# The first chunk's attention heads and reciprocals are loaded two steps sooner, its projection starts one batch sooner

## The diff under test

SP now issues `load_att(0)`, `load_rec(0, 0)` and the load of `wp_c` in the loop at step 4, behind `store_rows(5)`, and `load_rec(0, 1)` directly behind `store_recips(5)`, ahead of the stores of step 6. POOL multiplies groups 0 and 1 of chunk 0 between the tables of steps 6 and 7, and groups 2 and 3 after the tables of step 7. The projections stand ahead of batches 2 to 5 in place of 3 to 6, the roots ahead of units 14 and 20 in place of 17 and 22. `bp_c` is loaded ahead of `store_recips(6)` and has a semaphore of its own. `heads_in(1)` and `recips_in(1)` stand ahead of `store_pair(7, 0)`.

```diff
-PROJ_AT = [3, 4, 5, 6]
-ROOTS_AT = [17, 22]
+PROJ_AT = [2, 3, 4, 5]
+ROOTS_AT = [14, 20]
 ...
             for it in range(1, STEPS - 2):
                 ...
                 store_rows(it + 1)
+                if it == GROUPS:
+                    for n in range(2):
+                        sp.wait_ge(att_stored[n], 16 * GROUPS)
+                    sp.wait_ge(recs_out, 16 * GROUPS)
+                    load_att(0)
+                    load_rec(0, 0)
+                    sp.dma_start(wp_c[:, :, :], ...).then_inc(c_wp, 16)
             load_pair(STEPS - 1, 1)
             store_pair(STEPS - 3, 1)
             store_recips(STEPS - 3)
-            for n in range(2):
-                sp.wait_ge(att_stored[n], 16 * GROUPS)
-            sp.wait_ge(recs_out, 16 * GROUPS)
-            load_att(0)
-            load_rec(0, 0)
-            sp.dma_start(wp_c[:, :, :], ...).then_inc(c_wp, 16)
+            sp.wait_ge(c_mul, 2)
+            load_rec(0, 1)
             store_pair(STEPS - 2, 0)
             store_rows(STEPS - 1)
             store_pair(STEPS - 2, 1)
-            sp.wait_ge(c_mul, 2)
-            load_rec(0, 1)
-            store_recips(STEPS - 2)
             sp.wait_ge(b_pv, (STEPS - 1) * NS)
             sp.wait_ge(b_max, STEPS * NM)
+            sp.dma_start(bp_c[:, :], bp).then_inc(c_bp, 16)
+            store_recips(STEPS - 2)
             sp.wait_ge(b_rows, 32 * STEPS)
-            sp.dma_start(bp_c[:, :], bp).then_inc(c_wp, 16)
             ...
-            store_pair(STEPS - 1, 0)
             heads_in(1)
             recips_in(1)
+            store_pair(STEPS - 1, 0)
             store_pair(STEPS - 1, 1)
 ...
             for it in range(2, STEPS):
                 tables(it)
-            normalise_heads(0)
+                if it == STEPS - 2:
+                    normalise_heads(0, range(0, 2))
+            normalise_heads(0, range(2, GROUPS))
 ...
-            dve.wait_ge(c_wp, 32)
+            dve.wait_ge(c_bp, 16)
 ...
-                    pe.wait_ge(c_wp, 32)
+                    pe.wait_ge(c_wp, 16)
```

More of the change, by code:

```diff
@@ L471, in build @@
         c_wp = sem("c_wp")
+        c_bp = sem("c_bp")
         c_sraw = [sem(f"c_sraw{n}") for n in range(2)]
@@ L644, in _ @@
                 sp.wait_ge(v_stored[s], 16 * CHUNKS)
[L645 to L655, removed]
             rec_chunks = rec_d.rearrange("(b g) h (c n) -> b c g h n", b=B, c=HALVES)
@@ L667, in load_att @@
                 sp.dma_start(att_c[:, :, :], att_d[c].rearrange("g p n -> p g n")).then_inc(c_att, 16)
-            for n in range(2):
-                sp.wait_ge(att_stored[n], 16 * GROUPS)
-            sp.wait_ge(recs_out, 16 * GROUPS)
-            load_att(0)
-            load_rec(0, 0)
-            sp.dma_start(wp_c[:, :, :], wp.rearrange("(d p) n -> p d n", p=P)).then_inc(c_wp, 16)
+            for it in range(1, STEPS - 2):
+                load_pair(it + 1, 1)
+                store_pair(it - 1, 1)
+                store_recips(it - 1)
+                load_pair(it + 2, 0)
+                store_pair(it, 0)
+                store_rows(it + 1)
+                if it == GROUPS:
[4 more added lines that the diff above has]
+                    load_rec(0, 0)
+                    sp.dma_start(wp_c[:, :, :], wp.rearrange("(d p) n -> p d n", p=P)
+                                 ).then_inc(c_wp, 16)
+            load_pair(STEPS - 1, 1)
+            store_pair(STEPS - 3, 1)
+            store_recips(STEPS - 3)
+            sp.wait_ge(c_mul, 2)
+            load_rec(0, 1)
+            out_chunks = out.rearrange("b (h t p) n -> (b h) p t n", h=HALVES, p=P)
             store_pair(STEPS - 2, 0)
@@ L854, in _, with normalise_heads @@
             pool.wait_ge(b_rows_init, 2)
[L855 to L860, removed]
+            def normalise_heads(c, groups=range(GROUPS)):
+                for g in groups:
                     if g == 0:
@@ L866, in normalise_heads @@
                                        ).then_inc(c_mul, 1)
-            normalise_heads(0)
+            for it in range(2, STEPS):
+                tables(it)
+                if it == STEPS - 2:
+                    normalise_heads(0, range(0, 2))
+            normalise_heads(0, range(2, GROUPS))
             for k in range(2):
```

## The computation

```
x = x + layernorm(attention(layernorm(x)))          # eps 1e-5
x = x + layernorm(experts(layernorm(x)))

attention(x): q, k, v = split(x @ w_qkv + b_qkv)    # (512, 1536)
              s = q k^T / 32 + alibi, causal        # per head, 1024 x 1024
              softmax(s) v, then @ w_proj + b_proj  # (512, 512)
experts(x):   gate scores = sigmoid(x @ gate_w.T); two best of 8 by score + bias
              routed: rows scaled by their score, silu(x w1) * (x w3) @ w2 in bf16
              shared: silu(x @ sw1.T) * (x @ sw3.T) @ sw2.T
```

## Baseline

| | us |
|---|---|
| median of 3 runs (872.83 to 880.83) | 876.15 |
| the profiled execution's own time | 875.72 |
| its span, first to last instruction | 873.5 |
| PE busy in the span | 768.8 (88%) |
| DVE / ACT / POOL busy | 475.0 / 380.3 / 238.4 |
| mean granted clock of the PE | 0.948 |

### One profiled run, no edit

One profiled execution on the slowest core, in us unless ns is written; L12 is line 12 of the kernel. 1 busy time (PEld: TensorE's weight loads), 2 busy tenths in 40 slices (PEclk: granted clock), 3 DMA queues, 4 the chain that ended last, 5 costly groups with the idle time before them and its releaser, 6 DMA issues. The chain is left out here.

```text
span 873.5 us, 13974 instructions
## 1 busy us (share of the span) xinstructions
PE 768.8 (88%) x4674; PEld 490.3 (56%) x4674; DVE 475.0 (54%) x1161; ACT 380.3 (44%) x714; POOL 238.4 (27%) x202
## 2 busy tenths in 40 slices
PE   4999999839999999999999797869697759999975
PEld 3878776625555555555554343355555547777743
DVE  5634536825666666666665025374737334744166
ACT  5221211015666666666666438144545534444111
POOL 3800004414333232333331102134341450000472
PEclk9999999958999999999999899889899889999988
DMA  9999958281445444444444503342641326994265
GB/s 296 249 282 285 338 198 259 98 194 27 106 105 117 100 115 111 109 98 100 98 99 137 163 1 110 117 144 92 217 157 55 116 72 147 309 252 121 92 221 206
DMA packets 108257, 133.44 MB, mean 153 GB/s; under 512 B 51296, under 2 KB 70368, under 8 KB 107168
## 3 DMA queue, kind: packets, MB, share of 16 engines
q1 hardware_dynamic: 86208, 106.84, 43.2%
q0 software_dynamic: 15728, 19.73, 10.2%
q10 hardware_dynamic: 6256, 6.03, 2.1%
HBM read 84.53 MB, written 50.59 MB: 155 GB/s over the span
## 5 line engine op out<-in xcount | busy, mean ns | idle before, releaser
L1166 DVE CUSTOM_DVE_ANT_0 ps<-ps,alibi 128x1024 f32<-128x1024 f32 (+7 forms) x256 | 191.6, 776 | 117.6 <-PE ps L1568 93.3
L970 ACT ACTIVATE probs<-ps,key_bias 128x512 f32<-128x512 f32 (+3 forms) x384 | 193.6, 582 | 134.4 <-PE ps L1637 89.4
L826 POOL TENSOR_SCALAR alibi<-rel_b,slp 128x1024 f32<-128x1024 f32 x32 | 91.2, 2849 | 258.7 <-DVE rowmax L1166 167.8
L1568 PE MATMUL ps<-k_st,q_st 96*128 96x512 f32 (+3 forms) x384 | 131.7, 399 | 19.8 <-DMA k_st<-qk_split 12.3
L1653 PE MATMUL ps<-probs,v_st 128*32 128x512 f32 (+3 forms) x768 | 145.7, 498 | 0.9 <-ACT probs L970 0.6
L1653 PE MATMUL ps<-probs,ones 128*32 128x512 f32 (+3 forms) x768 | 145.7, 498 | 0.0
L1568 PEld LDWEIGHTS ps<-k_st,q_st 96*128 96x128 f32 x384 | 64.8, 194 | 79.9 <-DVE rowmax L1166 48.0
L1630 PE MATMUL ps<-q_st,k_st 98*128 98x512 f32 (+3 forms) x384 | 105.3, 363 | 3.2 <-ACT probs L970 2.7
L1630 PEld LDWEIGHTS ps<-q_st,k_st 98*128 98x128 f32 x384 | 66.3, 193 | 20.0 <-ACT probs L970 9.7
L1653 PEld LDWEIGHTS ps<-probs,v_st 128*32 128x32 f32 x768 | 38.7, 110 | 68.8 <-issue 30.7
L1777 PE MATMUL ps<-xsT,w13r 128*128 128x256 bf16 (+1 forms) x552 | 67.4, 280 | 9.8 <-DMA xsT<-rows_by_expert 9.7
(11 more groups left out here) (181 smaller groups left out, 1184.2 us busy)
## 6 DMA issues: line engine op xcount, KB each, us to landing
qk_split<-qk_out SPq DMA_DIRECT2D x32, 512.0 KB, 8.6
q_st<-qk_split SPq DMA_DIRECT2D x48, 256.0 KB, 4.5
k_st<-qk_split SPq DMA_DIRECT2D x48, 256.0 KB, 6.2
results_by_tile<-ro ACTq DMA_DIRECT2D x23, 256.0 KB, 2.9
w13r<-in_w POOLq DMA_DIRECT2D x16, 352.0 KB, 33.7
x_a<-in_x SPq DMA_DIRECT2D x4, 1024.0 KB, 8.1
v_rows<-v_out SPq DMA_DIRECT2D x16, 256.0 KB, 3.9
v_st<-v_rows SPq DMA_DIRECT2D x16, 256.0 KB, 5.9
```

The lines of the kernel that those rows point to most:

```text
L826: pool.tensor_scalar(alibi[h % 2][:, :], rel_b[:, :], slp[:, it % GROUPS, h:h + 1], None, ALU.mult).then_inc(b_alibi, 1)
L970: act.activation(probs[:, v % 4, e, 0:width], ps[:, score_bank(v, e), 0:width], ACT.Exp, bias=key_bias[it % 2][:, 2 * pair + e, j - 4 * qc ...
L1166: dve.tensor_tensor_reduce(scores, scores, alibi[h % 2][:, S - width:S], 1.0, -3e38, ALU.add, ALU.max, rowmax[:, h, i:i + 1]).then_inc(b_m ...
L1568: last = pe.matmul(ps[:, max_bank(u) + c // 512, 0:w], q_st[it % 2][0:96, h, i * P:(i + 1) * P], k_st[it % 2][0:96, h, c:c + w], start=Tru ...
```

## Timing with the edit

The kernel now needs 0.92% less time.

| | before | changed |
|---|---|---|
| median of 10 runs each, us | 876.23 (872.83 to 880.83) | 868.24 (867.02 to 870.47) |
| the profiled execution's own time | 875.72 | 867.77 |
| mean granted clock of the PE | 0.948 | 0.953 |

The ratio is 0.9908, with a 95% interval of 0.9881 to 0.9935: 8.1 us less, between 5.7 and 10.4. The forecast was 863.5 in a range of 859 to 869. So the time lies in the range and the direction is right, but a third of the 12.3 us is missing. By the prediction's own classes this is the one within 1%, which had a chance of 0.20, and not the one under 867.4, which had 0.76.

What follows compares the result with a forecast made beforehand. The PE bounds stage B, standing still in two places in step 7 where POOL's multiplications come late. Against 875.72 us, 5.59 + 2.50 + 3.95 + 2.04 - 1.0 - 0.8 = 12.3 gave a forecast of 863.5, range 859 to 869.

Steps and rivals of the forecast that it cites:

- the one within 1%: Outcome class: time within about 1% (8.8 us) of no change; chance 0.20.
- the one under 867.4: Outcome class: faster by more than about 1% (8.8 us); chance 0.76.
- First stall and its clock: Step 7, ahead of the first projection: PE's wait for POOL goes, gain 5.59; slow clock behind it goes, 2.50.
- Second stall and its clock: Start of stage C: PE's wait for POOL's chunk 1 goes, gain 3.95; slow clock in its projection, 2.04.
- The roots: ACT's second root may wait while DVE's normalisations meet POOL's multiplications; loss 1.0, between -4.0 and +1.0.
- what the moved loads collide with: Step 5: k rows for step 6's maxima land late behind the moved loads; loss 0.8, bounds 0 and 8.9.
- the upper bound: Step 6's k rows land at 419.7, later by wp_c's whole 9.4: stall 6.4 plus 2.5 of clock, loss 8.9.
- Rival 1: Second root waits 2.5 us, PE enters stage C slow: roots lose 4.0, the 2.04 is gone; 868.5, chance 0.14.
- Rival 2: Heads of step 6 land late by the upper bound; 871.5, chance 0.07.
- Rivals 3 and 4: 3: moved loads starve step 6's maxima, 878.8, chance 0.04. 4: first wait isn't POOL's and stays, 875.7, chance 0.05.

Runs made afterwards that it cites:

- the run with the heads' order alone: The kernel before with only heads_in(1) and recips_in(1) moved ahead of store_pair(7, 0); median 873.04 us, ratio 0.9965.

## Review

### Why the prediction was right, and where it was off

**Right.** Each mechanism was there. *First stall and its clock*: no gap, 3.14 us. The prediction leaves out that the PE also waited there for `bp_c` (`c_wp` of 32). In the kernel before that landed 3.4 behind its issue at 492.26, at 495.7; POOL was done 1.2 later, and in all four profiles with this code the PE starts 0.10 or 0.11 behind POOL's end, although the row of the run with the heads' order alone names `bp_c`:

```profile
492.26 0.37 SPq L687 DMA_DIRECT2D bp_c<-in_bp  x1
```

```profile
497.59 6.21 PE L1668 MATMUL ps<-wp_c,att_c 128*128 128x512 f32 x8 [5.53 <-DMA bp_c<-in_bp]
```

So the reading holds. But with the heads sooner and this wait kept, the PE would by an estimate from these rows still have stood until 495.7, 4.3 of the 5.59 us; taking `bp_c` off it is part of the gain, and no run separates the two.

*Second stall and its clock*: POOL done 8.7 us early, 7.13 us. *The roots*: measured as the time from batch 2's start (489.40 before, the first projection's start after) to the last copy, the loss is 48.39 - (55.36 - 8.09) = 1.1 in the profile after, and 0.1 in the second one of that kernel, for the 1.0 that I took. The two other profiles with these slots and order of heads, 48.5 and 46.8, give 1.2 and -0.4. The reason that I gave, POOL and DVE at the same place, is the row of 3.87. The Trainium skill ("SBUF — State Buffer", SBUF: two separate sides) has the rule that whichever starts first holds the shared pair for its whole instruction; the two orders of `s_lo` and the multiplications agree with it as to who loses, 5.39 against 2.98 us for POOL, though POOL's first multiplication stayed behind both instructions of `s_lo` and not one (4.17 us for it alone in the profile of the earlier trace rows).

**Mis-sized: what the moved loads collide with.** The place, the order of the transfers and even the way of counting held: in the profile after `wp_c`, issued at 400.7, lands 10.0 later, and the last k transfer, issued at 406.3 and 10.6 under way, 6.2 us behind it, for the 6.0 that I had put there. But `wp_c` landed 1.0 later than reckoned (410.7, less the 1.6 of chance, for 408.1), and I gave the slow clock only to the upper bound, with a stall of 6.4. The sign that I named, a wait of over 2 us for `k_st`, came in three of the five profiles. In the five profiles with all the loads ahead of the pair, the waits are 1.80 to 3.19 us, the clock fell in four of them, and step 5 is 2.0, 3.6, 3.9, 4.2 and 6.4 us longer: 4.0 on average, where I took 0.8. With 4.0 the sum is 12.3 - 3.2 = 9.1, inside the measured 5.7 to 10.4.

**Mis-sized: the second stall, by the state of the kernel before.** 3.95 + 2.04 is what it costs in the profile that I read and in one of two more; in the third PE starts 0.6 behind the last copy, at full clock. The term was the gain of one of two ways in which the kernel before runs, and a median over its runs holds both. How often it goes which way isn't known from three profiles, so what this takes from the 9.1 stays open.

**Put at nothing: the way from stage C on.** "What follows in stage C is chained to the PE and moves with it" doesn't hold to the microsecond. Between the two profiles the account is: 8.09 for the first stall, 3.89 and 1.94 for the second and its clock, less 1.12 for the roots and 2.04 in step 5, so 10.8; of this, 1.6 is lost by chance ahead of step 5 and 1.2 behind stage C's first transposes (316.5 against 315.3). That leaves 7.9 of the 8.0 us by which the spans differ (873.5 and 865.5). The cause of the 1.2 stays open.

**Rivals.** Rival 1 has its time (868.5 against 868.24) but not its reason. Its sign came, ACT idle for 1.51 ahead of the second root and the PE waiting 2.24, but the roots cost about 1, not 4, and the PE came into stage C at full clock. As the range ended at 869 for this rival, that the time lies inside it is in part luck. Rival 2 was the mechanism that took most, at under half of its price. Rivals 3 and 4 didn't occur.

### What to carry to other kernels

A load that is moved to a quiet moment is paid for by whatever is issued next on that queue: look for the first transfer behind it that an engine at its limit waits for, and put the load behind that one instead. Here that was worth 3.6 us, close to half of what the move had gained at the first stall. A wait of under 2 us on a PE at its limit should be priced with the chance of a half-speed stretch behind it, and a gain read from one profile should be looked up in a second one, when two engines meet there.

### What was unexpected of the hardware

The granted clock fell to the 1.2 GHz level behind a PE wait of 1.80 us in one run, and stayed at 1.00 behind one of 1.83 in another; the step lost 3.6 and 2.0 us. Which of DVE and POOL began first, DVE by 0.10 and 1.33 us in two profiles, POOL by 1.78 in the third, went with 4.58 or 1.26 us of PE idleness and 9.1 or 7.1 us for the projection behind it.
